# Sixteen heads of attention on one core: the attention loops of TensorE and ScalarE written out, and another order of the first loads

### What is the reference?

```python
def _layernorm(x): ...                       # no scale, no shift
def attn(x, w_qkv, b_qkv, w_proj, b_proj):   # x: 4096 rows of 256; 16 heads of width D = 16
    q, k, v = heads(x @ w_qkv + b_qkv)
    a = softmax(q @ k.T * D ** -0.5)         # 4096 x 4096 for each head
    return concat(a @ v) @ w_proj + b_proj
def ffn(h):                                  # scores against 1024 keys, the best 8 kept and softmaxed,
    ...                                      # weighted values, times a gate, added to h
x = x + _layernorm(attn(_layernorm(x)))
x = x + _layernorm(ffn(_layernorm(x)))
```

### Which lines change?

The loops `Fori` over head pairs on TensorE and over heads and iterations on ScalarE become Python loops, so every head and iteration has instructions of its own, with constants where loop registers stood. The twelve loads of head 0 are split by semaphore: the six for the maxima (slots 3, 4, 5) come first, then the six for the scores, and all start when groups 0 and 2 are in DRAM instead of all four. TensorE waits for the first six before the maximum matmuls, and for the others before the first scores. The twelve loads of head 1, formerly issued at once, are each held back until attention has made a number of steps (`pv_done`), as those of later heads already were.

```diff
         v_evac = sem("v_evac")
         v_biased = sem("v_biased")
         stack_in = [sem(f"stack_in{b}") for b in range(NB)]
+        first_max_in = sem("first_max_in")
+        first_score_in = sem("first_score_in")
         s_ready = sem("s_ready")
         exp_done = sem("exp_done")
         m_ready = sem("m_ready")
...
                     dst = parts_dram[g // 2, :, (g % 2) * P:(g % 2 + 1) * P, bass.ds(c * CH, CH)]
                     sp.dma_start(dst.rearrange("r f t -> f r t"), qk_part[:, g, :, :]).then_inc(parts_out[g], 16)
 
-            for g in range(4):
-                sp.wait_ge(parts_out[g], 16 * (NC + 1))
-
-            def load_stack(h, b, after=None):
+            def load_first(slots, done):
+                for n in slots:
+                    for stack, qk, part in ((k_stack, 1, SLOT_K[n]), (q_stack, 0, SLOT_Q[n])):
+                        sp.dma_start(stack[SLOT_ROW[n]:SLOT_ROW[n] + D, 1, 0:T].bitcast(F32),
+                                     parts_dram[qk, part, 0:D, :]).then_inc(done, 16)
+
+            def load_stack(h, b, after):
                 for n, (row, pq, pk) in enumerate(zip(SLOT_ROW, SLOT_Q, SLOT_K)):
                     for m, (stack, qk, part) in enumerate(((k_stack, 1, pk), (q_stack, 0, pq))):
-                        if after is not None:
-                            sp.wait_ge(pv_done, after + (2 * n + m) * LOAD_EVERY)
+                        sp.wait_ge(pv_done, after + (2 * n + m) * LOAD_EVERY)
                         sp.dma_start(stack[row:row + D, b, 0:T].bitcast(F32), parts_dram[qk, part, h * D:(h + 1) * D, :]
                                      ).then_inc(stack_in[b], 16)
 
-            load_stack(0, 1)
-            load_stack(1, 0)
+            for g in (0, 2, 1, 3):
+                sp.wait_ge(parts_out[g], 16 * (NC + 1))
+                if g == 2:
+                    load_first((3, 4, 5), first_max_in)
+                    load_first((0, 1, 2), first_score_in)
+            load_stack(1, 0, 1 + CREDIT[pv_done])
             for h in range(2, H):
                 load_stack(h, (h + 1) % NB, (h - 1) * PAIRS * KG + CREDIT[pv_done])
 
...
                 for a in range(2):
                     exponential(g, a, 0)
 
-            def attend_head(h, b):
-                with act.Fori(0, PAIRS - 1) as j:
-                    attend(h * PAIRS + j, (b, j * 2 + 2))
-                attend(h * PAIRS + (PAIRS - 1), (1 - b, 0))
-
-            with act.Fori(0, H // NB - 1) as r:
-                attend_head(r * NB, 1)
-                attend_head(r * NB + 1, 0)
-            attend_head(H - 2, 1)
-            with act.Fori(0, PAIRS - 1) as j:
-                attend(j + (H - 1) * PAIRS, (0, j * 2 + 2))
+            for it in range(ITS - 1):
+                h, j = (it + 1) // PAIRS, (it + 1) % PAIRS
+                attend(it, ((h + 1) % NB, 2 * j))
             attend(ITS - 1, None, {17: 0, KG - 1: 1})
 
 
...
                        (b, PAIRS - 1, chunks_ahead(b, PAIRS - 1)))
                 attend(first + (PAIRS - 1), b, PAIRS - 1, chunks_ahead(b, PAIRS - 1), (1 - b, 0, chunks_ahead(1 - b, 0)))
 
-            pe.wait_ge(stack_in[1], 16 * LOADS)
+            pe.wait_ge(first_max_in, 16 * LOADS // 2)
             for c in range(AHEAD):
                 for k in range(16):
                     for e in range(2):
...
             max_row(1, S_BANK[-1 % SRING])
             pe.wait_ge(vhead_ready, 1)
             pe.wait_ge(rows_set, 2)
+            pe.wait_ge(first_score_in, 16 * LOADS // 2)
             for g in range(LAG):
                 step(g, 0, 1, 0, chunks_ahead(1, 0), None)
-            with pe.Fori(0, H // NB - 1) as r:
-                next_loaded(r * NB, 1, r + 1)
-                next_loaded(r * NB + 1, 0, r + 2)
-            next_loaded(H - 2, 1, H // NB)
+            for h in range(H - 1):
+                next_loaded(h, (h + 1) % NB, h // NB + 1)
 
             def transpose_weights():
                 pe.wait_ge(w3_in, 16 * W3_LOADS)
```

### Where does the old version spend its time?

How to read it: one execution, slowest core, us unless ns; L and a number is a source line. 1 busy time by engine, 2 the same in 40 slices (tenths; PEclk the granted TensorE clock), 3 DMA queues, 4 the chain that set the end, 5 groups by cost and what they waited for, 6 DMA issues and landing times.

```text
span 3262.9 us, 80910 instructions
## 1 busy us (share of the span) xinstructions
PE 3107.3 (95%) x26983; PEld 1366.9 (42%) x26983; DVE 2833.9 (87%) x3108; ACT 2504.8 (77%) x4551; POOL 260.8 (8%) x810
## 2 busy tenths in 40 slices
PE   8799999999999999999999999999999999988883
PEld 3444443344344434443444344434434444456652
DVE  5389999999999999999999999999999999456666
ACT  6158888888888888888888888888888888733333
POOL 2300000000000000000000000000000000011103
PEclk9689999999999999999999999999999999989996
DMA  7700101010101011000101010101010100000001
GB/s 259 88 1 1 34 8 28 14 27 14 25 17 24 18 21 21 21 21 15 27 14 27 12 30 11 30 8 34 8 34 8 34 9 22 1 1 0 0 0 52
DMA packets 27390, 83.30 MB, mean 26 GB/s; under 512 B 4641, under 2 KB 15633, under 8 KB 24018
## 3 DMA queue, kind: packets, MB, share of 16 engines
q1 hardware_dynamic: 26818, 77.84, 10.7%
q0 software_dynamic: 272, 1.05, 0.1%
HBM read 57.90 MB, written 20.97 MB: 24 GB/s over the span
## 4 chain that ended last, share of the span: by engine, by line
PE 93%; DVE 2%; issue 2%; ACT 1%; DMA 1%; POOL 1%; DVEq 0%; SPq 0%; POOLq 0%; ACTq 0%
PE ps L1022 41%; PE ps L1031 36%; PE ps L1239 3%; PE ps L998 3%; PE ps L1188 2%; PE ps L957 2%; PE ps L1041 1%; PE ps L1228 1%; PE ps L971 1%; PE ps L1163 1%; PE ps L1049 1%; PE ps L949 1%; DMA q_stack<-qk_parts 1%; ACT q_raw L619 0%; PE ps L1205 0%
## 5 line engine op out<-in xcount | busy, mean ns | idle before, releaser
L750 DVE TENSOR_REDUCE partial<-ps 128x1 f32<-128x1024 f32 x2048 | 2482.1, 1223 | 179.1 <-PE ps L998 156.0
L569 ACT ACTIVATE work<-ps 128x512 f32<-128x512 f32 x4096 | 2203.3, 597 | 366.3 <-PE ps L1022 151.3
L998 PE MATMUL ps<-k_stack,q_stack 48*128 48x512 f32 x4096 | 1523.2, 451 | 25.2 <-DMA q_stack<-qk_parts 17.0
L1022 PE MATMUL ps<-q_stack,k_stack 64*128 64x512 f32 x4096 | 1513.1, 449 | 21.0 <-issue 19.4
L1031 PE MATMUL ps<-work,v_head 128*32 128x256 f32 x16384 | 1300.9, 392 | 0.0
L1022 PEld LDWEIGHTS ps<-q_stack,k_stack 64*128 64x128 f32 x4096 | 634.8, 185 | 822.2 <-ACT work L569 695.3
L998 PEld LDWEIGHTS ps<-k_stack,q_stack 48*128 48x128 f32 x4096 | 635.4, 187 | 60.9 <-DVE partial L750 32.8
L1031 PEld LDWEIGHTS ps<-work,v_head 128*32 128x32 f32 x16384 | 330.3, 108 | 701.3 <-ACT work L569 575.5
L415 POOL CAST nm_parts<-negmax 128x4 bf16<-128x4 f32 x128 | 24.8, 193 | 2267.5 <-DVE negmax L757 2266.6
L1239 PE MATMUL ps<-k_raw,q_raw 128*128 128x256 f32 x512 | 127.3, 405 | 17.8 <-ACT q_raw L619 17.8
L619 ACT ACTIVATE q_raw<-ps 128x1024 f32<-128x1024 f32 x32 | 32.7, 1023 | 131.5 <-PE ps L1228 131.5
(11 more groups left out here) (128 smaller groups left out, 1110.9 us busy)
## 6 DMA issues: line engine op xcount, KB each, us to landing
k_stack<-qk_parts SPq DMA_DIRECT2D x96, 256.0 KB, 4.2
q_stack<-qk_parts SPq DMA_DIRECT2D x96, 256.0 KB, 4.1
qk_parts<-qk_part SPq DMA_DIRECT2D x32, 512.0 KB, 2.8
x_sb<-L_attn_x SPq DMA_DIRECT2D x8, 512.0 KB, 10.9
out<-work SPq DMA_DIRECT2D x8, 512.0 KB, 2.9
k_raw<-L_ffn_aux_values SPq DMA_DIRECT2D x1, 1024.0 KB
work<-L_attn_w_qkv POOLq DMA_DIRECT2D x1, 768.0 KB, 7.7
q_raw<-L_ffn_aux_keys SPq DMA_DIRECT2D x1, 512.0 KB
```

The source lines that it names most:

```text
L569: act.activation(probs[:, g % DEPTH, a, :], ps[:, bank, :], ACT.Exp, scale=SCALE).then_inc(exp_done, 1)
L750: dve.tensor_reduce(partial[:, k // 4, k % 4:k % 4 + 1], ps[:, 2 * slot:2 * slot + 2, :], AX.XY, ALU.max).then_inc(max_used, 1)
L998: last = pe.matmul(ps[:, 2 * slot + e, :], q_stack[HALF:HALF + ROWS, b1, c * CH + (k // 4) * P:c * CH + (k // 4 + 1) * P], k_stack[HALF:HA ...
L1022: pe.matmul(ps[:, bank, :], k_stack[0:HALF, b, P * g:P * (g + 1)], q_stack[0:HALF, b, at:at + CH], start=True, stop=True).then_inc(s_ready, 1)
```

### What were the times without the change?

| | before |
|---|---|
| time, median of 3 | 3265.24 us (3263.46 to 3269.75) |
| profiled execution, its span | 3264.68 us, 3262.9 us |
| TensorE matmuls (PE) busy | 3107.3 us, 95% |
| weight loads (PEld), beside them | 1366.9 us |
| VectorE (DVE) | 2833.9 us, 87% |
| ScalarE (ACT) | 2504.8 us, 77% |
| GpSimd (POOL) | 260.8 us |
| chain that ended last | PE 93%, DVE 2%, issue 2% |

### What did the forecast say?

TensorE was taken to bound the kernel in attention, with gaps at its six jumps back. Loop 28.5 us plus loads 12.5 us made 41 us: 3265.2 - 41 = 3224 us, range 3214 to 3240.

### Did it help?

The kernel now needs 1.3% less time.

The changed kernel takes 3224.22 us (median of 6 runs, 3208.62 to 3228.81) beside 3265.3 us before, a ratio of 0.9867 with a 95% interval of 0.9846 to 0.9889: 41 us less, the time that was predicted. Its profiled execution took 3224.15 us, with a span of 3222.4 us. Five of the six runs took 3223 to 3229 us at a mean granted clock of 0.972 to 0.974, and one 3208.62 us at 0.979; the profile is of one of the five.

A forecast was written before the change was run, and what follows sets the result against it.

The forecast's parts named there:

- 28.5 us for the loop: TensorE's loop over head pairs in attention: written out, its six jumps back go, 6 x 4.75 us, all on the path.
- 12.5 us for the loads: Start of TensorE: six of twelve 256 KB loads take 12.5 us of 25.01, so maxima start about 12.5 us earlier.
- ScalarE has slack and its jumps hold nobody up, so its loops give nothing.: ScalarE's loops in attention: writing them out was claimed to give nothing; the whole loop gain was put on TensorE's jumps.
- At most 17.0 us can go: First loads: upper limit on their gain, the 17.0 us that TensorE waits for loads at the start.
- The rival that did not come: TensorE and ScalarE written out: instruction fetching brings a 4.75 us gap in each of 64 iterations, 3528 us; slower given 0.03.

### Why the total was right, though two steps were not

The total was predicted at 3224 us and came out at 3224.22. The sum behind it was 28.5 us for the loop and 12.5 us for the loads. The two traces give 25.3 us and 17.7 us, less 2.5 us behind attention. That the total hit so closely is luck: the errors of the two terms, and the loss at the end, cancel.

**The main cause, the jumps.** Most of the gain is the six jumps back at the end of every second head, where both TensorE and ScalarE start another pass over two heads. In the kernel before TensorE stood there 19.4 us in all, about 3.2 us each time, and the matmuls behind the gap ran at a granted clock of 0.56 for 6.75 us (first jump). Iterations with a jump took 45.81 us in the mean and the others 41.01 us, so 4.80 us a jump and 28.8 us for six: the predicted size. That it is the jump and not the register arithmetic of the waits was shown by letting TensorE loop over four heads: with two jumps left the kernel took 3232.65 us and had two gaps (6.5 us in all), and its other iterations were as short as in the written-out kernel.

The Trainium skill, "Runtime: NRT & Kernel Launch", section "Instruction fetch mechanics", says that instructions are prefetched in sequence and that a taken branch to a target outside the current window forces a fetch before execution can go on.
**A step that failed: "ScalarE has slack and its jumps hold nobody up, so its loops give nothing."** With ScalarE's loops put back and TensorE's written out the kernel took 3257.33 us, where the loads alone, with both engines looping, gave 3251.55 us. ScalarE's jump is as dear as TensorE's: it stops for 3.14 us, TensorE stands 3.11 us behind it, and those iterations take 47.1 us. ScalarE's slack is spread over each step; the score banks and probabilities between the two engines do not carry TensorE through 3 us. In the kernel before the two jumps fell together and their gaps overlapped, and the trace named only one. With TensorE's loop alone put back the kernel took 3254.08 us, 0.4% less than before, where the loads alone gave 0.6%. So the 28.5 us came out near only because the change wrote out both, which was luck; either half alone gave nothing beyond the loads. Only ScalarE's outer loop matters: with its inner loop put back and the rest written out the kernel took 3220.07 us.

**A term left out: the pace of the iterations.** Of the 28.8 us, 3.4 us came back, since iterations without a jump went from 41.01 us to 41.06 in the mean (62 of them; the last two, where the feed-forward stage begins, are left out here and in all these means). The run with ScalarE's inner loop put back has 41.00 us, and the four traces with that loop have 41.00 to 41.02 us where the four without it have 41.06 to 41.08, so it goes with the written-out form of that inner loop. Why it is so was not found.

**A term mis-sized: the loads.** Half of the 25.01 us that the chain shows was taken for six of twelve loads. But that piece begins with the last of twelve issues, at 89.88 us; the first load went out at 84.85 us. Twelve loads took 30.1 us from the first issue to the start of the maxima at 114.93 us, of which half is 15.0 us, and the maxima did start 15.25 us earlier, at 99.68 us. With TensorE made to wait for all twelve loads the maxima started at 114.46 us and the kernel took 3241.9 us, so nearly all of it is the number of loads waited for, and not the earlier start or the second head's loads. With the new order of loads alone the kernel took 3251.55 us, 17.8 us less than before. The other 2.5 of the 17.7 us lie in the maxima's stage, which took 88.83 us from its first matmul to the first combining one before and 86.36 us after. The granted clock is 0.50 in the first 5 us of the maxima before (115 to 120 us) and 1.00 after. This part is not the same in every run: in the trace with the new loads alone the clock was 0.64 in the first 4.8 us and the stage took 87.92 us. In the six traces in which six loads are waited for, the first combining matmul came 15.0 to 17.7 us earlier than before, so the loads give 15 to 18 us where 12.5 were predicted. "At most 17.0 us can go" left out the clock; two of the six traces passed it, at 17.7 and 17.3 us.

**The rival that did not come:** a gap in each iteration from fetching new instructions all the time. The changed kernel moves fewer instructions, not more: 3.36 MB by the larger instruction queue where it was 3.90 MB (the profile page's lines on the queues), and TensorE has no gap behind "issue" in attention.

### What carries over to other kernels?

When two engines that feed each other loop over the same long body, a jump back of either can stop both, and a trace that blames one engine can hide the other: write out both or neither. ScalarE's short inner loop cost nothing here and can stay. Price a gap by the distance between the same instruction in iterations with and without it, since that includes the slower clock behind it. When the chain shows one piece for a queue of loads, count the time from the first issue, and wait only for those loads that the next stage reads.

### What did the runs show of the hardware that was not expected?

- A jump of one engine alone cost more than both at the same place: 47.1 us iterations with ScalarE's, 46.7 with TensorE's, 45.8 and 46.1 with both (in the kernel before and with the loads alone). What is behind it stays open.
- In the kernel before the six iterations with a jump alternate between about 46.3 and 45.3 us. Behind the first gap (3.15 us) the granted clock was 0.56 for 6.75 us, behind the second (860.5 to 868 us) 0.77 for 7.5 us, so the same gap cost different stretches at 1.2 GHz.
